# Pairing the values matmuls in attention's last item, and centring the third row tile earlier at the end

### What is the reference?

```python
h = _sln(hidden, w, ln_g, ln_b, Wg, bg, Wb, bb)
qkv = (h @ Wqkv.T + bqkv).reshape(B, N, num_heads, hd, 3)
...
energy = jnp.einsum('bhqd,bhkd->bhqk', q, k)
att = jax.nn.softmax(energy, axis=-1) / D ** 0.5
out = jnp.einsum('bhqk,bhkd->bhqd', att, v)   # then the heads are joined
...
out = out @ Wp.T + bp
h1 = out + hidden
h2 = _sln(h1, w, ln_g, ln_b, Wg, bg, Wb, bb)   # layer norm, scaled and shifted
return h2 + h1
```

### Which lines change?

The values of the last item's tiles 0 to 13 are issued in pairs, behind the second score of tiles 2, 4, ... 14; tile 14's follow alone at tile 15, and tile 15's behind the loop, as before. At the end VectorE centres row tile 2 ahead of the last steps of row tiles 1 and 0, and not behind them.

```diff
-        PAIR_AT = range(2, KT * END + 1, 2)
+        LAST_TILE = KT * ITEMS - 1
+        PAIR_AT = range(2, KT * ITEMS - 1, 2)
...
-                for m_ in (n - 2, n - 1) if n in PAIR_AT else (n - 1,) if item == END and kt > 0 else ():
+                for m_ in (n - 2, n - 1) if n in PAIR_AT else (n - 1,) if n == LAST_TILE else ():
                     if tiles[m_][1] in PE_SUMS[tiles[m_][0]]:
                         sums(*tiles[m_])
                 if kt == 2 and item > 0:
                     finish(item - 1)
-                for m_ in (n - 2, n - 1) if n in PAIR_AT else (n - 1,) if item == END and kt > 0 else ():
+                for m_ in (n - 2, n - 1) if n in PAIR_AT else (n - 1,) if n == LAST_TILE else ():
                     values(*tiles[m_])
...
             centre(1)
             centre(0)
+            centre(2)
             finish(1)
             finish(0)
-            for t in BY_ACT[1:]:
-                centre(t)
-                finish(t)
+            finish(2)
+            centre(LAST)
+            finish(LAST)
```

### What did one profiled run look like?

How to read it: one execution, slowest core, us unless ns; L and a number is a source line. 1 busy time by engine, 2 the same in 40 slices (tenths; PEclk the granted TensorE clock), 3 DMA queues, 4 the chain that set the end, 5 groups by cost and what they waited for, 6 DMA issues and landing times. The chain is left out here.

```text
span 979.7 us, 13251 instructions; the slowest of 8 cores (976.4 to 979.7 us)
## 1 busy us (share of the span) xinstructions
PE 953.7 (97%) x4894; PEld 701.9 (72%) x4894; DVE 618.8 (63%) x929; ACT 431.9 (44%) x1006; POOL 300.9 (31%) x225
## 2 busy tenths in 40 slices
PE   5999999999999999999999999999999999999997
PEld 3777888887778888888888888878788544444343
DVE  4889988877854533234242444349899767666795
ACT  3864545445744312221221123154522566666675
POOL 1212232122101222022011201322420599999402
PEclk9999999999999999999999999999999999999999
DMA  8573342224253301111010132497597207010201
GB/s 272 159 196 132 123 150 77 81 71 143 92 156 115 111 26 51 33 43 44 22 43 22 61 91 64 129 138 189 125 193 166 62 1 162 2 43 1 55 1 43
DMA packets 49038, 90.31 MB, mean 92 GB/s; under 512 B 5403, under 2 KB 6151, under 8 KB 48776
## 3 DMA queue, kind: packets, MB, share of 16 engines
q1 hardware_dynamic: 46858, 85.36, 32.5%
q10 hardware_dynamic: 2116, 4.11, 2.1%
HBM read 58.38 MB, written 15.80 MB: 76 GB/s over the span
## 5 line engine op out<-in xcount | busy, mean ns | idle before, releaser
L1422 DVE TENSOR_REDUCE all_mx<-psum 128x1 f32<-128x512 f32 x256 | 160.7, 682 | 50.3 <-PE psum L1403 50.0
L1896 ACT ACTIVATE l_prob<-psum 128x512 f32<-128x512 f32 x256 | 131.6, 614 | 58.6 <-PE psum L1962 58.2
L1229 DVE CAST ff_gh<-ff_g 128x512 fp32r<-128x512 f32 x64 | 30.4, 476 | 187.8 <-ACT ff_g L1193 185.2
L1193 ACT ACTIVATE ff_g<-psum,l_cols 128x512 f32<-128x512 f32 x64 | 44.2, 690 | 235.1 <-PE psum L74 235.0
L1875 POOL TENSOR_TENSOR l_acc<-l_acc,l_prob 128x2048 f32<-128x2048 f32 x27 | 124.6, 4617 | 8.7 <-ACT l_prob L1896 5.6
L72 PE MATMUL psum<-l_rows_hi,l_w_lo 128*128 128x512 f32 x208 | 82.5, 397 | 1.1 <-DVE l_rows_lo L584 1.1
L74 PE MATMUL psum<-l_rows_hi,l_w_hi 128*128 128x512 f32 x208 | 81.3, 391 | 0.0
L73 PE MATMUL psum<-l_rows_lo,l_w_hi 128*128 128x512 f32 x208 | 81.3, 391 | 0.0
L72 PE MATMUL psum<-ff_w_hi,ff_gl 128*128 128x512 f32 x192 | 75.7, 394 | 0.3 <-DVE ff_w_lo L150 0.3
L1962 PE MATMUL psum<-all_qst,all_kst 98*128 98x512 f32 x192 | 74.8, 432 | 0.8 <-ACT l_prob L1896 0.8
L1403 PE MATMUL psum<-all_kst,all_qst 96*128 96x512 f32 x192 | 73.8, 403 | 1.5 <-DVE all_mx L1422 1.3
(11 more groups left out here) (281 smaller groups left out, 2148.3 us busy)
## 6 DMA issues: line engine op xcount, KB each, us to landing
win_sw<-win_ev SPq DMA_DIRECT2D x50, 128.0 KB, 2.1
ff_w_raw<-in_w_ff SPq DMA_DIRECT2D x20, 256.0 KB, 3.0
win_late<-in_x SPq DMA_DIRECT2D x16, 256.0 KB, 2.9
x<-win_late SPq DMA_DIRECT2D x16, 256.0 KB, 2.1
ff_xw<-x SPq DMA_DIRECT2D x16, 256.0 KB, 3.0
ff_xres<-x SPq DMA_DIRECT2D x16, 256.0 KB, 2.6
x<-ff_xo SPq DMA_DIRECT2D x16, 256.0 KB, 2.0
qkv_xw<-x SPq DMA_DIRECT2D x16, 256.0 KB, 6.1
```

The costliest lines, as they stand in the source:

```text
L1193: act.activation(g[:, c_ % 2], ps_f[c_ % 2], ACT.Gelu_apprx_tanh, bias=cols[:, COL["b_ff1"] + c_:COL["b_ff1"] + c_ + 1]).then_inc(gelu_don ...
L1422: dve.tensor_reduce(self.mx[:, p, col:col + 1], self.bank(at), AX.X, ALU.max).then_inc(self.done, 1)
L1896: act.activation(prob[:, kt % RING, h], ps_st[:, count(item, U, HG * kt + h) % BANKS, :], ACT.Exp).then_inc(exp_done, 1)
```

### What were the times without the change?

| | before |
|---|---|
| time, median of 3 runs | 981.38 us (980.85 to 982.72) |
| profiled execution: its time | 981.49 us |
| span of its slowest core | 979.7 us (the eight: 976.4 to 979.7) |
| TensorE busy | 953.7 us (97%) |
| VectorE busy | 618.8 us (63%) |
| ScalarE busy | 431.9 us (44%) |
| GpSimd busy | 300.9 us (31%) |
| mean granted TensorE clock | 0.996 to 0.998 of full speed |

### What was expected?

TensorE, busy without pause before, would wait for ScalarE's exponentials once values are paired. Attention +1.2 us (+0.7, +0.5, about 0) and the end -0.5 us sum to +0.7 us: 982.1 us, range 981.0 to 983.3.

### Did it help?

The edit hardly moved the run time (+0.24%).

| | before | after |
|---|---|---|
| time, median of 15 runs | 981.73 us | 984.16 us |
| ratio to before | | 1.0024 (95%: 1.0016 to 1.0033) |
| profiled execution: time, slowest core's span | 981.49, 979.7 us | 984.16, 982.4 us |
| spans of the eight cores | 976.4 to 979.7 us | 978.2 to 979.3, and one of 982.4 us |
| TensorE / VectorE / ScalarE / GpSimd busy | 953.7 / 618.8 / 431.9 / 300.9 us | 957.3 / 619.5 / 431.5 / 302.8 us |

The kernel became slower by 2.4 us (the interval says 1.6 to 3.2 us). The prediction was 982.1 us, with 981.0 to 983.3 as its range. Some executions of every kernel here are longer, with a lower granted clock on the cores of one die; the ratios leave them out, and on the chip where one die was so in nearly all executions only the mean span of the other die's cores (4 to 7) is used.

What follows compares the result with a forecast made beforehand.

Steps and rivals of the forecast that it cites:

- term for attention: Last item's attention: pairing the values blocks makes the kernel slower on balance, +1.2 us.
- term for the end: Kernel end: centring the third row tile fills 0.47 us of VectorE's 0.65 us idle time, -0.5 us.
- mechanism in attention: Last item: three score banks leave ScalarE idle in the long values block; six more exponentials delay the next pair: 5.82 us period.
- about 0.3 us per pair: Last item: saving if TensorE were the only limit, from one fewer matmul shape change and the slower matmuls around each block.
- four pairs with products: Last item, pairs with output products on both tiles: period 5.82 us, 0.18 more than now, +0.7 us for four.
- the first two pairs: Last item's first two pairs, whose tiles had fewer products and were shorter: estimated at +0.5 us together.
- the last pair: Last item's final pair, with the identity matmuls: about 0.
- chain runs without another wait: Kernel end: after the earlier centring, VectorE runs to the last store without another wait, part of the -0.5 us.
- The rival: Last item: ScalarE catches up inside the pair, TensorE keeps 0.3 us in seven pairs, 978.8 us; faster by over 0.2%: 0.06.

### Why the prediction fell short

The main cause of the slowdown is the values pairs of the last item. They lengthen the stretch from its first score behind the third item to the sums of tile 14 from 42.22 to about 43.90 us, 1.7 us, on every core whose clock stays full there. With only tiles 0 and 1 paired it was 42.4 us, with all pairs but that one 43.7 us, and with nothing but the new order at the end 42.2 us as before. The time went from 981.73 to 984.16 us, 2.4 us more, where the prediction had 0.7. Of the 1.7 us that it missed, 0.5 lie in its term for attention, 0.2 in its term for the end, and about 1.0 in the slowest core, whose cause stays open.

**The mechanism in attention held.** The prediction said that pairing saves TensorE a change of matmul shape and still loses, because ScalarE runs dry behind three score banks during the long values block and the next pair must wait for six more exponentials. The traces show it. ScalarE's idle time per two tiles went from 1.51 to 1.69 us, its eight exponentials take 4.19 us (4.13 before), and the period of two tiles went from 5.64 to 5.87 us. In it TensorE's weight load for a single score twice waits 0.30 us until ScalarE has done an exponential; in the tiles with products it did not before. Between these exponentials and the values stood a product of three matmuls, between the even tile's two scores. With the products shifted so that none stands there, and TensorE's work the same, the period fell to 5.62 us.

Of what TensorE saves, the Trainium skill, TensorEngine Tiling (Array Packing), Key Properties, says that changing the tiling mode drains the engine. This trace agrees in kind: a values block of one tile, with the return to scores, takes 1.00 us, and one of two tiles 1.85, so that 0.15 us is saved per pair there. The prediction's "about 0.3 us per pair" also counted slower matmuls around the block, and no run separates those.

**The size of the attention term failed.** The prediction said "Attention: +1.2 us", and it was 1.7. Its parts were: four pairs with products at 0.18 us each, and they cost 0.23 us each (5.87 for 5.82: 0.03 more up to the values and 0.02 more in the block); the first two pairs at 0.5 us together, and they cost 0.2 and 0.4; and the last pair, between identity matmuls, "about 0", for which it gave no reason, and it cost 0.15 (two tiles took 5.98 us before and 6.12 after).

**The end term failed in one of its steps.** The prediction gave back 0.5 us, because VectorE would fill its idle 0.65 us with a centring and its "chain runs without another wait". The first half came true: VectorE's chain of centrings and last steps starts 0.49 us earlier behind the last sums of attention. Nor does a last step now follow directly on the centring that it needs, for the third row tile, which saves another 0.17 us (such a pair starts 0.84 us apart, other neighbours 0.66 to 0.67). But ahead of the very last step a new wait of 0.44 us appeared, on every core. VectorE now reaches the centring of the last row tile earlier, so that it runs beside GpSimd's power of the same tile, which takes 0.97 us there and took 0.55 us before. The last two operations stand 1.19 us apart and not 0.84, which takes 0.35 us back. The end gained 0.32 us, in the changed kernel and with the new order alone.

Together, 1.7 - 0.3 = 1.4 us on every core, where the prediction had 0.7.

**The slowest core got worse by more than that, and this is not settled.** The prediction took one core for the time. The measured 2.4 us (1.6 to 3.2) is about 1 us over what every core pays. In the profiled execution the slowest core, 982.4 us where the others end by 979.3, had reached the last item latest and then ran the first new pair with a granted clock of 0.62 of full speed over 4.5 us, which cost it 1.6 us (45.50 us for the stretch). Core 4 had the same fall. Over all the profiled executions here, 5 of 32 cores of kernels with that pair had the fall at it, and 0 of 32 cores of kernels without it at that place. With that pair undone, the whole change measured 1.0007 of before and not 1.0024.

Against this stands that the fall may have moved and not been added. Before, four of eight cores had one, all in the third item's last tiles, and one of them was the slowest; after, three cores had it there and two at the new pair. The slowest core before began the last item at 917.86 us with its fall behind it, the slowest after at 917.55 us with its fall ahead. Between the third item's last tiles and tile 14 of the last, 15 of 32 cores had a fall in the kernels with the new pair, and 15 of 32 in those without it (three of the former had two, none of the latter). The mean granted clock of the eight cores was 0.998 after and 0.997 before. The intervals of the two ratios overlap, and with the first pair alone none of eight cores had the fall at it. So the fall explains why this one core was the slowest in this one execution; that it makes up the missing 1 us over all executions is possible and not shown.

**The rival** named in the prediction, that ScalarE catches up inside the pair and 978.8 us results, did not come about: its idle time grew.

### What carries over to other kernels?

Joining two short blocks of one engine saves that engine's switching and doubles the time in which the engine that feeds on it gets nothing; compare the doubled block with the buffers between the two (here three banks, and ScalarE had 0.71 us of work left when the pair of 1.85 us began). Then ask what stands on the hand-over back: here a product between two scores, and with none there each period was 0.25 us shorter, where the pairing had added 0.23. Over the last item that was 1.0 us, of which the spans showed 0.2. When an operation is drawn forward into an idle slot, look at what the other engines do at its new time, and on eight cores read the change core by core before looking at the time of the slowest.

### What did the hardware show that was not expected?

A 128x1 power on GpSimd took 0.55 us beside a VectorE operation that reads one input from SBUF and one from PSUM (975.17 us, core 4 before, beside the last step), and 0.97 us beside one that reads two from SBUF (974.00 us, core 4 after, beside the centring of 973.81 to 974.56 us). The lines before, core 4:

```profile
975.00 0.75 DVE L2171 SCALAR_TENSOR_TENSOR out_xres<-out_ln,out_rstd,psum 128x512 f32<-128x512 f32 x1
975.17 0.55 POOL L2102 TENSOR_TENSOR out_rstd<-out_vareps,all_half 128x1 f32<-128x1 f32 x1
```

The Trainium skill, SBUF — State Buffer, "SBUF: two separate sides", says that a VectorE operation with two SBUF inputs and a GpSimd operation that reads SBUF lock each other out of a shared pair of ports: whichever starts first has it for the whole instruction. In the order centring first, the rows agree with it: the power ended 0.41 us behind the centring and 0.42 us late. In the other order they do not: the power of core 4 after at 971.15 us, 0.02 us ahead of a centring with two SBUF inputs, took 0.55 us and the centring its usual 0.75.

TensorE's granted clock fell to its lower level while the engine had just been busy 5.69 of 6.00 us (core 5 after, at 921 us), and elsewhere behind a less busy stretch (1.98 of 3.00 us, core 4 before, at 906 us). It did so on some cores of a program and not on others, in places that differ from core to core of one execution: core 0 before was busy 2.10 of the same 3.00 us and kept its full clock.
